# Node counting beside the first steps of a graph layer: eight compare buffers, an earlier first node step, and a copy issued one stage earlier

### What is the reference?

```python
N, E, D, R, B = 6250, 100000, 256, 16, 8

def rgcn_layer(x, edge_index, edge_type, edge_attr, basis, att, root, bias):
    weight = einsum('rb,bio->rio', att, basis)
    H = einsum('ni,rio->nro', x, weight)
    src, dst = edge_index with a loop n -> n of the last type added for each node
    msg = H[src, et] * ea[:, None]
    summ = segment_sum(msg, dst, num_segments=n)
    cnt = segment_sum(ones_like(ea), dst, num_segments=n)
    return summ / cnt[:, None] + x @ root + bias

h = layernorm(x)
h = relu(layer_norm(h + rgcn_layer(h, ..., basis1, ...)))
h = relu(layer_norm(h + rgcn_layer(h, ..., basis2, ...)))
x = x + h
x = x + ffn(layernorm(x))   # experts, gated by a graph attention over 131072 edges
```

### What does the change do?

The compares get eight buffers in place of two; they fill the whole of `sums[0]`. TensorE's count of chunk s stands behind slot s, not behind slot s+2. The steps that turn the counts into a reciprocal per node move by a few slots (on TensorE from 69 and 76 to 67 and 72; on VectorE from 67, 74 and 82 to 71, 75 and 80). `CENSUS` goes from 70 to 64, so the node steps of layer 0 up to about the 22nd are due up to six slots earlier; the later ones stay where they are. The copy of the input into `x_pad` is issued at the end of the prelude's queue of loads and stores, with a wait for it there, and no longer at the start of layer 0.

```diff
-PACE, CENSUS = SLOTS // NT, 70
+PACE, CENSUS = SLOTS // NT, 64
...
                             e.dma_start(h_d[0][t0 * P:t1 * P, :].rearrange("(t p) c -> p t c", p=P), xall[:, t0:t1, :]).then_inc(h_kept, 16)
+                        e.dma_start(x_pad[0:N, :], a["x"]).then_inc(x_copied, 16)
                         e.wait_ge(h_kept, 16 * LOADS)
+                        e.wait_ge(x_copied, 16)
...
-                    one = [sums[0][:, j, 0:2, :].rearrange("p b w -> p (b w)").bitcast(BF16).rearrange("p (s w) -> p s w", w=WS) for j in range(2)]
+                    one = [sums[0][:, :, :, :].rearrange("p c b w -> p (c b w)")[:, j * 2 * P:(j + 1) * 2 * P].bitcast(BF16).rearrange("p (s w) -> p s w", w=WS) for j in range(8)]
...
-                            if m >= 2:
-                                e.wait_ge(c_used, m - 1)
-                            v.tensor_tensor(one[m % 2][:, :, :], rel_t[:, 16 * m:16 * m + n].unsqueeze(2).to_broadcast([P, n, WS]),
+                            if m >= 8:
+                                e.wait_ge(c_used, m - 7)
+                            v.tensor_tensor(one[m % 8][:, :, :], rel_t[:, 16 * m:16 * m + n].unsqueeze(2).to_broadcast([P, n, WS]),
...
-                                if s == CHUNKS + 3:
+                                if s == CHUNKS + 7:
                                     take_counts()
-                                if s == CHUNKS + 10:
+                                if s == CHUNKS + 11:
                                     spread_counts()
-                                if s == CHUNKS + 18:
+                                if s == CHUNKS + 16:
                                     invert()
...
-                                if 2 <= s < CHUNKS + 2:
-                                    count(s - 2)
-                                if s == CHUNKS + 5:
+                                if s < CHUNKS:
+                                    count(s)
+                                if s == CHUNKS + 3:
                                     turn_counts()
-                                if s == CHUNKS + 12:
+                                if s == CHUNKS + 8:
                                     sum_counts()
...
-                            e.dma_start(x_pad[0:N, :], a["x"]).then_inc(padded, 16)
                             e.wait_ge(zero_set, 2)
                             e.dma_start(x_pad[N:NP, :], zeros[0:NP - N, :]).then_inc(padded, 16)
...
-                            e.wait_ge(padded, 32)
+                            e.wait_ge(padded, 16)
```

More of the change, by code:

```diff
@@ L173, in prelude @@
                 ps = [sc.enter_context(nc.psum_tensor(f"p_ps{q}", [P, 512], F32)) for q in range(8)]
-                (padded, made, blocks_in, first_in, x_set, att_in, step, row_of, rows_in, grouped, summed, spread_out, got_kn, turned,
+                (padded, made, blocks_in, first_in, x_set, x_copied, att_in, step, row_of, rows_in, grouped, summed, spread_out, got_kn, turned,
                  rooted, typed, mixed, h_kept) = (
-                    sem(f"p_{n}") for n in ("padded", "made", "blocks_in", "first_in", "x_set", "att_in", "step", "row_of",
+                    sem(f"p_{n}") for n in ("padded", "made", "blocks_in", "first_in", "x_set", "x_copied", "att_in", "step", "row_of",
                                             "rows_in", "grouped", "summed", "spread_out", "got_kn", "turned", "rooted", "typed", "mixed", "h_kept"))
@@ L943, in count @@
                             for i in range(n):
-                                t = nc.tensor.matmul(psC[:, 4 * m + i:4 * m + i + 1], one[m % 2][:, 4 * i:4 * i + 4, :].rearrange("p s w -> p (s w)"), ones_b[:, :],
+                                t = nc.tensor.matmul(psC[:, 4 * m + i:4 * m + i + 1], one[m % 8][:, 4 * i:4 * i + 4, :].rearrange("p s w -> p (s w)"), ones_b[:, :],
                                                      start=True, stop=True)
```

### What does the profiler show before the change?

The page is one execution under the profiler, slowest core; times in us unless marked ns, Lnnn a source line. Parts: engine busy times, 40 slices in busy tenths (PEclk is TensorE's granted clock), DMA queues, the critical chain, the costliest instruction groups (busy, mean ns, idle before and its releaser), DMA issues. The chain is left out here.

```text
span 5007.2 us, 62940 instructions
## 1 busy us (share of the span) xinstructions
PE 3733.0 (75%) x17472; PEld 3049.4 (61%) x17472; DVE 2182.8 (44%) x4920; ACT 739.8 (15%) x1315; POOL 3298.0 (66%) x3325
## 2 busy tenths in 40 slices
PE   4669999999999799999999995999999920000010
PEld 2447888888887688888888884777777710000010
DVE  6435555555554456565656562222222200023446
ACT  0012222211100222221111000222222200000000
POOL 2336777777776677777777773777777777753300
PEclk8658999999999899999999997999999965555555
DMA  4315666555554566655555543211121111111237
GB/s 140 131 63 191 202 209 200 192 187 185 170 168 146 174 205 216 206 193 193 195 176 180 172 149 78 50 40 40 41 49 40 37 21 8 8 53 37 87 118 242
DMA packets 282493, 649.97 MB, mean 130 GB/s; under 512 B 80995, under 2 KB 177028, under 8 KB 256045
## 3 DMA queue, kind: packets, MB, share of 16 engines
q0 software_dynamic: 132592, 271.43, 20.1%
q1 hardware_dynamic: 118721, 238.11, 14.2%
q10 hardware_dynamic: 30860, 136.47, 7.0%
HBM read 467.45 MB, written 186.31 MB: 131 GB/s over the span
## 5 line engine op out<-in xcount | busy, mean ns | idle before, releaser
L922 POOL DMA_INDIRECT e_got<-h_d,src_t x1960 | 1993.5, 1017 | 722.3 <-issue 417.5
L1013 PE MATMUL e_psA<-e_by_node,e_got 128*128 128x256 f32 x7840 | 1832.4, 391 | 135.1 <-DVE e_by_node L872 92.6
L1013 PEld LDWEIGHTS e_psA<-e_by_node,e_got 128*128 128x128 f32 x7840 | 1509.0, 196 | 355.3 <-issue 154.6
L1240 POOL DMA_INDIRECT rec<-gat_table,srt x1024 | 1019.9, 996 | 340.4 <-issue 311.8
L872 DVE SCALAR_TENSOR_TENSOR e_by_node<-iota_row,rel_t,coef 128x256 f32<-128x256 f32 x1960 | 899.1, 482 | 320.2 <-PE e_psA L1013 306.8
L982 PE MATMUL e_psX<-basis,e_sums 128*128 128x256 f32 x3136 | 697.4, 381 | 16.3 <-DMA e_sums<-sums_d 16.3
L982 PEld LDWEIGHTS e_psX<-basis,e_sums 128*128 128x128 f32 x3136 | 598.7, 191 | 141.2 <-issue 45.9
L1049 ACT ACTIVATE e_stage<-e_psA 128x512 f32<-128x512 f32 x392 | 234.1, 597 | 2376.4 <-PE e_psA L1013 2376.4
L514 DVE TENSOR_TENSOR gat_eq_lo<-gat_lo,iota_row 128x512 bf16<-128x512 f32 x256 | 177.3, 693 | 690.1 <-PE gat_ps L528 687.1
L1653 PE MATMUL f_psU<-f_xT,f_w 128*128 128x256 f32 (+1 forms) x1600 | 397.7, 389 | 35.4 <-ACT f_xT L1690 35.4
L1667 PE MATMUL f_psY<-f_w,f_hid 128*128 128x256 f32 x1568 | 390.8, 392 | 0.0
(11 more groups left out here) (323 smaller groups left out, 2386.0 us busy)
## 6 DMA issues: line engine op xcount, KB each, us to landing
sums_d<-e_stage ACTq DMA_DIRECT2D x98, 1024.0 KB, 4.6
e_sums<-sums_d SPq DMA_DIRECT2D x98, 1024.0 KB, 6.3
e_got<-h_d,src_t POOLq DMA_INDIRECT x1960, 3.2
o_y<-y_d SPq DMA_DIRECT2D x49, 512.0 KB
y_d<-f_y ACTq DMA_DIRECT2D x24, 1024.0 KB
rec<-gat_table,srt POOLq DMA_INDIRECT x1024, 2.3
e_own<-h_d SPq DMA_DIRECT2D x98, 128.0 KB
run_d<-rec SPq DMA_DIRECT2D x4, 2560.0 KB, 7.4
```

The costliest lines, as they stand in the source:

```text
L922: e.indirect_dma_start(out=got[:, j, :], out_offset=None, in_=h_d[l][:, :], in_offset=bass.IndirectOffsetOnAxis(ap=src_t[:, s:s + 1], axis ...
L1013: m = nc.tensor.matmul(psA[:, bass.ds(places[s % 4] + c * (CELL // 2), CELL // 2)], got[:, j, c * P:(c + 1) * P], by_node[s % MADE][:, :, ...
L1240: e.indirect_dma_start(out=rec[:, n, :], out_offset=None, in_=gat_table[:, :], in_offset=bass.IndirectOffsetOnAxis(ap=srt[:, n, 0:1], axis ...
```

### What were the times without the change?

| what | us |
|---|---|
| median of three runs | 5003.66 |
| profiled execution, its span | 5008.9, 5007.2 |
| TensorE busy, whole span | 3733.0 (75%) |
| first and last count matmul (L944) begin at | 176.1 and 400.8 |
| `x_pad` copy (6250 KB) issued at | 165.9 |
| last store of `h_d[0]` in the prelude (L471) issued at | 83.6 |
| DMA share from 100 to 150 us | 0.00 |
| DMA share from 160 to 170 us, TensorE busy | 1.02, 0.00 us |
| TensorE granted clock, each of the four stretches of 50 us from 200 to 400 us | 0.50 |
| TensorE granted clock and busy time, 500 to 550 us | 1.00, 50.00 us |

### What was predicted before the run?

It took a handshake between VectorE and TensorE, not an engine, to bound the kernel: 113 us from the counting slots, about 8 from the copy, 0 from node steps, less 1 or 2 for reordering, about 120: 4884 us, range 4850 to 4915.

### Faster or slower?

Run time went down by 2.8%.

The changed kernel took 4863.74 us (median of four runs, 4862.7 to 4865.09), beside 5006.06 us for the kernel before: a ratio of 0.9717, with a 95% interval from 0.97 to 0.9733. That is 142.3 us less (5006.06 - 4863.74). The profiled execution has a span of 4862.1 us, against 5007.2.

The account below looks back on a forecast made before the run.

Parts of the forecast that it names:

- The main cause: Counting slots: VectorE's compare waits for TensorE's count two chunks back, and TensorE for VectorE's matrix; undoing this gains 113 us.
- It is the buffers that free VectorE: Counting slots: with eight buffers VectorE can run seven chunks ahead, so a slot costs only the slowest engine.
- the moved count: Reordered count steps on TensorE: may cost 1 or 2 us.
- The clock: TensorE in the counting slots: mostly back to full, 1.5 us a slot, with some time at half, 2.2 us.
- the time of a counting slot: The 64 counting slots: 1.75 us each, 112 us in place of about 225, so 113 us less.
- The term for the copy, 8 us: Input copy moved from layer 0, where TensorE waited 13.6 us for first rows, to the prelude: gives about 8 us.
- That the prelude would hide it: End of the prelude: hardly any DMA traffic there, and over 60 us left to hide the copy.
- The earlier node steps: Node steps of layer 0: they add no work and take none away, and the last stay put: 0.
- The sum of 120 us: Whole kernel: all terms together give about 120 us less, a time of 4884 us.

### Why was the prediction right, and which terms were off?

**The main cause is as forecast: two engines took turns, and the change let them overlap.** In the counting slots VectorE compared a chunk only when TensorE had counted the chunk two before it. TensorE did that count only behind the slot matmuls of the compare's own slot. The matmuls of the next slot needed a node matrix that VectorE builds after the compare. One turn took 3.4 us: 2.07 us of slot matmuls, about 0.3 of counts, and 1.26 us in which TensorE waited for compare and node matrix. VectorE waited 158.7 us for counts. With the change that wait is gone, the first slot behind the counting starts at 261.4 us in place of 396.8, and these 135.4 us are nearly the whole of the 142.3 us gained. Eight buffers put into the kernel before, with nothing else, brought it from 5002.21 to 4873.22 us.

**"It is the buffers that free VectorE" was half of it.** The forecast credited eight buffers and treated the moved count as a cost of 1 or 2 us. The changed kernel with only two buffers took 4864.67 us, the same as with eight (4863.74). The loop needs both a late count and too few buffers; either edit opens it.

**The clock was rightly made part of the sum.** It sat at 0.50, the 1.2 GHz level, from 200 to 400 us, where TensorE worked 2.1 us and then waited 1.26 us in every slot. Twelve added matmuls per slot, put into the kernel before to fill that wait with the turns kept, brought the clock to 0.93 to 1.00 in stretches of 50 us, the slot matmuls from 2.07 to 1.13 us, and the kernel from 5002.21 to 4948.81 us. So the half clock cost 53.4 us; the changed kernel with two buffers gained 137.5 us beside the same runs. The Trainium skill, "TensorE: Matmul & The Clock Gate", section "What's actually happening", says that the clock follows how busy the engine has been of late; this trace agrees, with 0.50 before and 0.93 to 1.00 with the added matmuls.

**The term mis-sized is the time of a counting slot.** It was put at 1.75 us, a mean between 1.5 at full clock and 2.2 at half, so 112 us for 64 slots in place of about 225, a gain of 113 us. Measured from the start of the first slot to that of the slot behind the counting, 64 slots take 89.9 us (261.4 - 171.5) in place of 225.7, which is 1.40 us a slot and a gain of 135.4 us at that point. The clock came back within some 10 us of the first slot and stayed between 0.85 and 1.00 in every stretch of 20 us from 180 to 260 us; matmuls had a mean of 434 ns, near the 379 of full clock. Where it did fall, the loss was small, since the gathers set the pace: from 165 to 255 us they waited 5.5 us for TensorE, while they and their issue filled 86.0 (73.5 + 12.5). The forecast's 1.5 us at full clock, 1.36 of gather and 0.2 of issue, was near: 1.25 and 0.21. A slot could be a little shorter than these two together because ten gathers had been issued before the first slot's matmuls began.

**The term for the copy, 8 us, was wrong in its reason.** The forecast read the wait of 13.6 us for the first rows as the copy's doing. The wait is still 13.9 us with the copy gone, and the first slot matmul starts at 171.5 us in place of 171.1. The first gather is issued at 156.6 us and the copy was issued only at 165.9; the loads of the basis, issued from 155.9 us on, stand ahead of both, with the DMA queues full from 160 to 170 us in either kernel. That these loads hold the first rows is argued from the times of issue; no kernel without them was run. With the copy put back the kernel took 4871.44 us, 7.7 us more, timed beside another set of runs of the kernel before, but its trace is 3.1 us behind at the end of the counting and not at all at the last read of `x_pad` in layer 1. The rest lies in code that the copy doesn't touch, so a gain from moving it is neither shown nor excluded. That the prelude would hide it held: its last VectorE instruction began at 154.3 us before and 154.4 after.

**The earlier node steps were taken as 0, and that stays open.** With the node steps started six slots later again, and all else as changed, the kernel took 4875.91 us. That is 12.2 us more than the full change, timed beside another set of runs of the kernel before; the intervals of the two ratios overlap, and the trace has no loss in the layers.

The sum of 120 us lay under the measured 142.3 us mainly because the slot was priced too high, by some 22 us. Two smaller things happen to offset each other: the 8 us for the copy have no counterpart in the layers, and 7.6 us of the difference between the two spans arise behind the last read of `x_pad`, in code that the change leaves alone and that differed by up to 10.1 us between the profiled executions. That part of the agreement is luck.

### What carries over to other kernels?

When two engines wait for each other in every step, follow one item round the loop, and count by how many steps the consumer is late and how many buffers the producer has: here the loop opened with two steps of slack from the order alone, and with six from the buffers. So try the reordering first, which costs no memory. Price a stretch of alternating waits at the granted clock of its own rows, and what replaces it by the slowest engine, with TensorE's share worked out at both levels of the clock. Before a wait for first data is put down to a transfer, compare the issue times: here the copy was issued 9.3 us after the first gather, and the wait was the same without it.

### What did the runs show of the hardware that was not expected?

How long a gather issued by GpSimd takes depends on what VectorE is doing when the gather begins. In the counting stretches of four kernels (before, after, with two buffers, with eight compares) all 92 gathers that began while VectorE ran nothing took 0.95 to 0.96 us, also where VectorE began a compare or a node matrix within them. Those that began during an instruction of VectorE took up to 2.60 us: 1.18 us in a node matrix with a pause behind it, 1.37 us in a compare of the kernel before, and 1.69 us in a node matrix with a compare (two float32 inputs, bf16 out, 0.68 us) right behind it. Where VectorE ran the two without a pause, from 206 to 212 us, the gathers fell into step with VectorE, one for two pairs of compare and node matrix, 1.99 us apart. With 56 of the 64 compares left out the mean from 165 to 255 us fell from 1246 to 1036 ns, and the counting ended 11.6 us sooner. After the counting, where VectorE still builds the node matrices, the mean is 977 ns. In the changed kernel 50 of 68 gathers began during an instruction of VectorE, with eight compares 36 of 77. So the compares lengthen the gathers as they leave few pauses in which one can begin, and after the change the gathers, not TensorE, pace the counting slots. The Trainium skill, "GPSIMD Engine Reference", section "Specifications", says that GpSimd's SBUF interfaces are shared with VectorE and contended by instructions in a two-port mode or with two SBUF inputs. Compare and node matrix have two SBUF inputs each, and the gathers of 1.18 to 1.69 us agree; which of the two conditions acts was not tried.

TensorE's clock stood at 0.50 for 200 us although 51 of the 55 waits for VectorE in them were of only 1.26 us, one in each turn of 3.4 us. With the added matmuls, which left 0.57 us of wait in a turn of 2.46 us, it stood at 0.93 to 1.00.
